# Second-layer FFN matmuls of a fused two-layer recurrent kernel: two 256-column products split over two GRU steps, one hidden pair a step later, z times old state ahead of the remainder

**Profile.** The page is one execution under the profiler, slowest core; times in us unless marked ns, Lnnn a source line. Parts: engine busy times, 40 slices in busy tenths (PEclk is TensorE's granted clock), DMA queues, the critical chain, the costliest instruction groups (busy, mean ns, idle before and its releaser), DMA issues.

```text
span 517.3 us, 14296 instructions
## 1 busy us (share of the span) xinstructions
PE 444.0 (86%) x4868; PEld 329.3 (64%) x4868; DVE 362.7 (70%) x1954; ACT 281.7 (54%) x1332; POOL 11.3 (2%) x22
## 2 busy tenths in 40 slices
PE   4489999999898998688899898999998998997765
PEld 1177787778665555467667667667667767665532
DVE  3967656655851267888878878788888788788441
ACT  2345555555433465555665765765765765643534
POOL 2600000000000000000000000000000000000000
PEclk9979999999999999555555555555555555555556
DMA  7200000000000000000000000000000000000000
GB/s 245 53 2 3 1 0 0 0 0 1 1 2 2 0 1 2 0 3 3 1 3 1 13 2 11 0 0 10 0 0 10 0 0 13 1 2 11 2 1 20
DMA packets 6237, 5.43 MB, mean 11 GB/s; under 512 B 2514, under 2 KB 5268, under 8 KB 6196
## 3 DMA queue, kind: packets, MB, share of 16 engines
q1 hardware_dynamic: 5476, 4.57, 2.9%
q10 hardware_dynamic: 720, 0.34, 0.2%
HBM read 3.86 MB, written 1.05 MB: 9 GB/s over the span
## 4 chain that ended last, share of the span: by engine, by line
PE 64%; DVE 23%; ACT 6%; issue 5%; DMA 1%; DVEq 0%; ACTq 0%
PE psum L593 7%; PE psum L564 5%; PE psum L555 5%; PE psum L443 4%; PE psum L582 4%; PE psum L422 4%; PE psum L485 3%; DVE hg_hi L1306 2%; PE psum L545 2%; PE psum L561 2%; PE psum L478 2%; PE psum L565 2%; PE psum L680 2%; PE psum L351 2%; PE psum L402 2%
## 5 line engine op out<-in xcount | busy, mean ns | idle before, releaser
L806 ACT ACTIVATE g_r<-psum 128x16 f32<-128x16 f32 x128 | 23.6, 185 | 72.4 <-PE psum L565 70.8
L561 PEld LDWEIGHTS psum<-hg_hi,w_lo 128*128 128x128 f16 x254 | 28.2, 111 | 52.2 <-DVE hg_hi L1306 46.9
L561 PE MATMUL psum<-hg_hi,w_lo 128*128 128x16 f16 x254 | 42.7, 190 | 16.8 <-DVE hg_hi L1306 16.8
L826 ACT ACTIVATE add<-psum 128x16 f32<-128x16 f32 x128 | 23.7, 185 | 39.9 <-PE psum L565 37.7
L1249 DVE TENSOR_TENSOR rh_hi<-g_r,hg 128x16 f16<-128x16 f32 x127 | 22.2, 174 | 32.4 <-ACT g_r L806 30.8
L593 PE MATMUL psum<-relu,w_d 128*64 128x256 f32 x128 | 43.6, 660 | 1.2 <-ACT relu L867 1.2
L815 ACT ACTIVATE h_rnn<-psum,b_rnn 128x16 f32<-128x16 f32 x128 | 35.7, 279 | 10.6 <-PE psum L565 10.2
L564 PE MATMUL psum<-hg_lo,w_lo 128*128 128x16 f16 x254 | 36.8, 178 | 4.4
L1306 DVE TENSOR_TENSOR_SCAN hg_hi<-keep,add 128x32 f16<-128x32 f32 x128 | 28.6, 224 | 15.0 <-ACT add L826 11.0
L562 PE MATMUL psum<-hg_hi,w_hi 128*128 128x16 f16 x254 | 38.8, 174 | 0.0
L723 ACT ACTIVATE kbd<-psum,kmask 128x128 f32<-128x128 f32 x128 | 36.8, 390 | 0.0
(11 more groups left out here) (219 smaller groups left out, 1396.1 us busy)
## 6 DMA issues: line engine op xcount, KB each, us to landing
x_all<-in_x SPq DMA_DIRECT2D x4, 256.0 KB, 6.1
out_t<-x_all SPq DMA_DIRECT2D x8, 128.0 KB, 1.9
w_ff<-in_w_ff SPq DMA_DIRECT2D x1, 512.0 KB, 6.2
rep_f<-in_rep SPq DMA_DIRECT2D x1, 512.0 KB, 6.2
w_rec<-in_w_rec SPq DMA_DIRECT2D x1, 256.0 KB, 6.8
c_w<-in_c_w ACTq DMA_DIRECT2D x1, 192.0 KB, 4.9
w_qkv<-in_w_qkv SPq DMA_DIRECT2D x1, 192.0 KB, 4.6
w_gx<-in_w_gx SPq DMA_DIRECT2D x1, 192.0 KB
```

The source lines that it names most:

```text
L561: pe.matmul(ps, w_lo[:, w, :], hi, start=False, stop=False, skip_group_check=True)
```

**Starting point.**

| what | value |
|---|---|
| median of 3 runs | 518.18 us (518.0 to 518.5) |
| the profiled execution | 519.05 us, its span 517.3 us |
| TensorE matmul busy | 444.0 us, 86% of the span |
| VectorE busy | 362.7 us, 70% |
| ScalarE busy | 281.7 us, 54% |
| chain that ended last | TensorE 64%, VectorE 23%, ScalarE 6% |
| granted TensorE clock 260 to 500 us | 0.50 of full speed |
| waits of TensorE (loads and matmuls) for `rh_lo` (L1262) | 9.9 us in 54 waits |

**Reference program.**

```python
# layer 0: attention over the batch, then a quantized LoRA FFN (not touched)
x = x + attn(scale(cond, x));  x = x + ffn0(logits(cond, x))
# layer 1
x = x + complex_scan(rnn_tanh(x, cond))
def step(H, xs):                        # GRU, 128 steps in sequence, 16 rows each
    xz, xr, xh = xs
    Z = sigmoid(xz + H @ Whz.T + bhz)
    R = sigmoid(xr + H @ Whr.T + bhr)
    H_tilda = tanh(xh + R * H @ Whh.T + bhh)
    H_new = Z * H + (1.0 - Z) * H_tilda
    return H_new, H_new @ Whq.T + bhq
def ffn1(y):                            # y: the GRU's output
    s = einsum('btd,dm->btm', y, Win) + bin_            # 128 -> 64
    h = relu(s[..., None] * W1 + b1)                    # 64 x 16
    g = einsum('btmh,mh->btm', h, W2) + b2
    return einsum('btm,md->btd', g, Wout) + bout        # 64 -> 128
x = x + ffn1(gru(x, cond))
```

**Patch.** Four things move. In the tick of parity 1 the hidden product kk=1 goes from step 6 to step 7. The FFN's input product (256 columns, behind the candidate matmuls of step 3) becomes 128 columns there and 128 ahead of the candidate matmuls of step 4. The output product (256 columns, step 5 of the tick of parity 0) becomes 128 columns there and 128 ahead of the candidate matmuls of step 6. On VectorE the product z times the old state goes from behind `rh_lo` to ahead of it and of the scan work placed between. The number of matmul columns and of VectorE operations stays the same, and the semaphore counts follow.

```diff
-        FFN_AT = ({1: (2, 3), 2: (4, 5), 3: (6, 7)}, {5: (0,), 6: (1,)})
+        FFN_AT = ({1: (2, 3), 2: (4, 5), 3: (6, 7)}, {5: (0,), 7: (1,)})
@@ TensorE, ahead of the candidate matmuls
+                    if ffn and par == 1 and j == 4:
+                        pe.matmul(bank[7][:, 384:512], w_in[:, :], y_g[:, CH:2 * CH], start=True, stop=True,
+                                  skip_group_check=True).then_inc(i_mm, 1)
+                    if ffn and par == 0 and j == 6:
+                        pe.matmul(bank[7][:, 384:512], w_y[:, :], g_s[:, CH:2 * CH], start=True, stop=True,
+                                  skip_group_check=True).then_inc(q_mm, 1)
@@ TensorE, behind the candidate matmuls, par == 1 and j == 3
-                        pe.matmul(bank[7][:, 256:512], w_in[:, :], y_g[:, :], start=True, stop=True).then_inc(i_mm, 1)
+                        pe.matmul(bank[7][:, 256:384], w_in[:, :], y_g[:, 0:CH], start=True, stop=True,
+                                  skip_group_check=True).then_inc(i_mm, 1)
                     if ffn:
                         ffn_g(pair, FFN_AT[par].get(j, ()))
                     if ffn and par == 0 and j == 5:
                         pe.wait_ge(g_cp, pair + 1)
-                        pe.matmul(bank[7][:, 256:512], w_y[:, :], g_s[:, :], start=True, stop=True).then_inc(q_mm, 1)
+                        pe.matmul(bank[7][:, 256:384], w_y[:, :], g_s[:, 0:CH], start=True, stop=True,
+                                  skip_group_check=True).then_inc(q_mm, 1)
@@ ScalarE
-                        act.wait_ge(i_mm, pair + 1)
+                        act.wait_ge(i_mm, 2 * pair + 2)
@@ VectorE
-                dve.wait_ge(q_mm, pair + 1)
+                dve.wait_ge(q_mm, 2 * pair + 2)
@@ VectorE, each GRU step
                         dve.tensor_tensor(rh_hi[:, :], g_r[:, :], before, ALU.mult).then_inc(g_rh16, 1)
                         dve.tensor_tensor(rh[:, :], g_r[:, :], before, ALU.mult).then_inc(g_rh, 1)
+                        dve.wait_ge(g_zs, n + 1)
+                        dve.tensor_tensor(add[:, :, 1], g_z[:, :], before, ALU.mult).then_inc(g_zhs, 1)
 (scan and rsqrt work of steps 0 to 4)
                     if gru:
                         dve.wait_ge(g_rh, n + 1)
                         dve.tensor_tensor(rh_lo[:, :], rh[:, :], rh_hi[:, :], ALU.subtract).then_inc(g_rlo, 1)
-                        dve.wait_ge(g_zs, n + 1)
-                        dve.tensor_tensor(add[:, :, 1], g_z[:, :], before, ALU.mult).then_inc(g_zhs, 1)
+                        dve.wait_ge(g_zhs, n + 1)
@@ ahead of the state's scan
-                        dve.wait_ge(g_zhs, n + 1)
@@ the last pair's results
-                    if ffn and j == CT - 2 and isinstance(k, int) and k == NCH + 4:
+                    if ffn and j == CT - 1 and isinstance(k, int) and k == NCH + 4:
```

**Forecast.** The prediction took the GRU circle, eight steps a tick of about 2.3 us each, plus fillers TensorE still issues in some steps, as the bound; 518.2 - 1.3 + 3.5 = 520.4 us, range 516.0 to 523.0.

**Outcome.** Run time went up by 0.74%.

The change made the kernel slower: 523.76 us against 519.55 us, medians of 20 runs each taken side by side; the ratio is 1.0074 with a 95% interval of 1.0047 to 1.0100, some 3.8 us (2.4 to 5.2). The profiled execution's span grew from 517.3 to 520.5 us. Seven of the 20 runs before and ten of the 20 after belong to a group some 5 us longer than the rest; without them the medians are 518.5 and 521.7 us, 3.2 us apart, as the two profiled spans are.

The account below looks back on a forecast made before the run.

Parts of the forecast that it names:

- the price of the two splits: Output product over steps 5 and 6, input product over steps 3 and 4: to win 0.2 us in all.
- The output split: Steps 5 and 6 of the tick of parity 0: halving the output product loses about 0.22 us a pair.
- The first term: Step 5, parity 0: the 256-column product holds TensorE past the new state's readiness; half of it saves 0.27 us.
- The second term: Step 6, parity 0: the other half costs about 0.5 us, as TensorE is already full of gate inputs.
- The input split: Steps 3 and 4, parity 1: saves 0.25 us in step 3; its half falls into step 4's idle gap at no cost.
- kk=1, a hidden product one step later: Parity 1: 1.2 us saved in step 6, 1.05 us back in step 7, relus 0.1 us; net gain 0.15 us.
- z times the old state ahead of the remainder `rh_lo`: VectorE, steps 0, 1, 2 and 4: `rh_lo` comes 0.09 us later; 0.3 us a tick, taken as 3.5 us lost.
- the scan gains nothing, since it waits for the tanh: VectorE's scan of the new state: moving the z product ahead wins nothing there.

**Why the prediction was right in its direction and wrong in its steps.**

The prediction said slightly slower, by 2.2 us. The kernel became slower by a ratio of 1.0074, some 3.8 us, of which the profiled executions show 2.65 us in the 127 steps of the GRU, the serial loop that sets the time here, and 0.6 us after them. What came behind the last GRU step took 13.8 to 14.8 us in the eight profiled kernels with no relation to their edits, so that last part is assigned to nothing. The absolute time, 523.76 us, lies above the stated 516 to 523 us; 1.4 us of its distance from the forecast 520.4 us are the kernel before, which took 519.55 us beside it and not the 518.18 us that the sum began with. The step that failed is the price of the two splits: they were to win 0.2 us in all and cost 4.0 us.

**Main cause.** Two halves of 256-column products were moved from behind the candidate matmuls of one GRU step to ahead of those of the next, into places where TensorE had no room for them, and taking them out of their old places won nothing. With the output product's split alone the GRU steps took 2.41 us more in all; with the whole change and this split undone they took 1.99 us less than with the whole change, out of the 2.65 us that it adds. With the input product's split alone they took 1.56 us more.

**The output split, forecast as 0.27 us won and 0.5 us lost a pair, 1.5 us in all.** The first term failed. The prediction took the time by which TensorE is late for the state's first half-precision part as time to win. The gates need the second part, the remainder `hg_lo`, too. In the kernel before it ended at 389.39 us, just when the 256-column product let go of TensorE. In the kernel after TensorE began with the new state at 391.08 us, and its load for `hg_lo` came only at 391.41 us, 0.33 us later, released by `hg_lo`. So with the shorter product it waited for the remainder instead. Step 5 of the tick went from 2.18 to 2.16 us with this split alone. The second term was sized too high but of the right kind: step 6 went from 2.16 to 2.51 us, 0.35 us.

**The input split, forecast as 1.8 us won.** Wrong in sign. The same error left step 3 where it was, 2.32 us before and 2.33 us with this split alone. And the idle gap of step 4, 0.33 us before the load for the candidate's first matmul, wasn't free room for the half: it took 0.71 us up to the bias matmuls behind it, and these 0.43 us more. The candidate's matmuls were then late for both of their inputs, and the step grew from 2.46 to 2.63 us.

**kk=1, a hidden product one step later, forecast as 0.15 us won a pair, 1.05 us in all.** Right in its mechanism: 1.13 us off step 6, 1.03 us back in step 7. Its size was off because all ticks were counted alike. The last tick beside the GRU has no other product behind the candidate matmuls of step 7 and takes kk=1 for 0.09 us, where step 6 wins 1.15 us. With this move alone the steps took 1.91 us less, and the kernel's ratio was 0.9951 (0.9907 to 0.9995). This move hid part of the harm of the two splits.

**z times the old state ahead of the remainder `rh_lo`, forecast as 3.5 us lost and nothing won.** The sign was right. `rh_lo` did come later, by 0.07 to 0.08 us in steps 0 to 3 and by 0.02 us in step 4 of the middle ticks. But "the scan gains nothing, since it waits for the tanh" was wrong. In the kernel before the scan had two waits directly ahead of it, for the z product and for the tanh. The first had long been met, yet the scan began 0.10 us after the tanh's end (median of 128), and 0.03 us after it (median of 116) when only that wait was placed further ahead. This edit by itself made the GRU steps 2.63 us shorter, at a ratio of 0.9940 (0.9897 to 0.9983). The whole move of the z product made them 1.37 us longer. The product's place therefore costs about 2.63 + 1.37 = 4.0 us, and the dropped wait gives 2.63 us of it back. This is a difference of two runs, not a run of its own, and the moved wait didn't stand in quite the same place in both. Some 0.6 of the 4.0 us, and 0.9 of the 1.37, lie in four or five single steps, in or just ahead of which VectorE paused by up to 0.4 us for nothing that the trace shows; why is open. With the whole change such steps hold 0.8 of the 2.65 us. In the other steps it can be told which grow: where the circle of gates, candidate and new state sets the step, 0.06 us of later load of the remainder and 0.07 us of earlier scan cancel (step 1 of parity 1: 2.16 and 2.15 us); where a filler, a product that fills the gap while the circle is elsewhere, follows the candidate matmuls, the later remainder pushes the filler and the earlier scan finds TensorE busy, so the step grows by 0.07 us (step 1 of parity 0: 2.26 and 2.33 us).

The Trainium skill (Perfetto Trace Analysis, Identifying Dependency Chains) says that an instruction waiting on several engines may get EventSemaphore instructions ahead of it for the further conditions. The traces here agree: in the kernel before an EVENT_SEMAPHORE instruction stands right ahead of each of the 128 scans, with only the wait moved ahead of 12, and the scan begins 0.10 us after the tanh's end with it and 0.03 us without.

Thus the direction came out by luck, and the sum near by cancelling: the splits were forecast at 0.2 us won and cost 4.0 us as the sum of two runs, kk=1 at 1.05 us won and won 1.9 us, the z product at 3.5 us lost and cost 1.4 us. Without the splits' loss, z product and kk=1 alone add up to 0.5 us won.

**What to carry to other kernels.**

Before a filler (a product placed into a gap of a serial circle) is shortened or moved, find every input that the waiting group needs, not only the first: time up to a part that arrives later anyway can't be won. A gap in front of an instruction is free room only for what fits with everything that is already queued there. On a serial circle keep a single wait directly ahead of the instruction that the late input releases, and put waits that are met early further up, where the engine has slack.

**What the runs showed of the hardware that was not expected.**

Two waits directly ahead of a VectorE operation put its start 0.10 us after the last releaser's end (median of 128 scans), one wait 0.03 us (median of 116), although the other had been met long before. One of the two waits shows as a separate EVENT_SEMAPHORE instruction of VectorE's sequencer. Moving the wait that was met early further up was worth 2.63 us over 127 steps.

The edits of VectorE's program also came with pauses in a few single steps. In the worst, with the z product moved, an operation began 0.45 us after its input was complete, and VectorE had been idle for 0.39 us. In the kernels in which only matmuls moved no step grows like this. No run tells the cause.

A hidden product that fills only one half of TensorE's columns holds it as long as two products in both halves. In the kernel after, a pair in two halves:

```profile
381.08 1.12 PE L593 MATMUL psum<-relu,w_d 128*64 128x256 f32 x4
...
382.14 0.10 PEld L561 LDWEIGHTS psum<-hg_hi,w_lo 128*128 128x128 f16 x1 [0.76 <-DVE hg_hi L1314]
```

That is 1.06 us for the pair, against the 1.05 us of kk=1 alone in step 7. The load at 382.14 waited for TensorE: the scan that writes `hg_hi` had started at 381.41 and ended at 381.64. The granted clock was 0.50 of full speed in both, the lower of the two levels, 1.2 GHz.
